# Steady passes written out, pairs turned three places behind their scores, half-sized query and value tiles

## The edit

Three things are changed together. The steady bodies are no longer a loop: every one is written out, with constants for the counts. A pair is transposed three places behind its scores instead of two, with four tiles of probabilities instead of three, and the product with the values follows one place later. The room for the fourth tile is taken from the stage-A queries and values, which now hold two of the four quarters at a time. Some jobs are put at other places: the output projection of stage B (`os`) goes from the end of a body to the first place of the next, its layer norm and the transposes and projection behind it (`ln1`, `x2T`, `qc`) go one place back each. The number of pairs, matmuls and element-wise instructions stays the same. The last body's list is shifted in the same manner (left out below but for its end).

```diff
-P_RING, PT_RING = 3, 3
+P_RING, PT_RING = 4, 3
+
+LAG = 3
...
-        self.pairs = [p[1:] for p in carried]
-        self.ready = len(self.pairs)
-        self.waiting = [("AV", name, p // 2 - 1, stream) for name, p, stream in self.pairs[:1]]
...
-        if 0 <= g - 2 < len(pairs):
-            self.steps.append(("T",) + pairs[g - 2])
-        if self.ready <= g < len(pairs):
-            self.steps.append(("X",) + pairs[g])
-        self.steps.extend(self.waiting)
-        self.waiting = []
-        if 0 <= g - 2 < len(pairs):
-            name, p, stream = pairs[g - 2]
+        self.pairs = dict(enumerate((p[1:] for p in carried), -len(carried)))
+        self.places = 0
+
+    def score(self, *pair):
+        self.pairs[self.places] = pair
+        self.steps.append(("S",) + pair)
+
+    def advance(self, jobs):
+
+        g, pairs, steps = self.places, self.pairs, self.steps
+        if g - 1 in pairs:
+            steps.append(("R",) + pairs[g - 1])
+        steps.extend(jobs)
+        if g - LAG in pairs:
+            steps.append(("T",) + pairs[g - LAG])
+        if g in pairs:
+            steps.append(("X",) + pairs[g])
+        if g - LAG - 1 in pairs:
+            name, p, stream = pairs[g - LAG - 1]
             if p % 2:
-                self.waiting = [("AV", name, p // 2, stream)]
+                steps.append(("AV", name, p // 2, stream))
+        self.places += 1
...
-    head = [dma("k", "C"), ln("ln1"), job("x1T"), job("mask")]
+
+    late = [job("os", 0, "c")] * bool(carried)
+    head = [dma("k", "C"), job("x1T"), job("mask")]
     after = {
-        ("A", 0): [job("ks"), dma("save", "B"), job("k", 1)],
-        ("A", 1): [job("qs"), dma("q", "B"), job("q", 1), job("x2T")],
-        ("A", 2): [job("qc"), dma("q", "C"), job("v", 0)],
-        ("A", 3): [job("k", 2), job("q", 2), io("value_c")],
+        ("A", 0): late + [job("ks"), dma("save", "B"), ln("ln1"), job("k", 1)],
+        ("A", 1): [job("qs"), dma("q", "B"), job("q", 1)],
+        ("A", 2): [job("x2T"), job("v", 0)],
+        ("A", 3): [job("qc"), dma("q", "C"), job("k", 2), job("q", 2), io("value_c")],
...
-        ("C", 7): os * closed,
+        ("C", 7): [],
...
     if not closed:
-        for k in range(g, g + 3):
-            line.advance(k, [])
+        for _ in range(LAG + 1):
+            line.advance([])
...
-            carried = [("S", name, p, NEXT[stream]) for _, name, p, stream in before.pairs[-2:]]
+            carried = [("S", name, p, NEXT[stream]) for _, name, p, stream in before.pairs[-LAG - 1:]]
...
-        q0 = sb("q0", [P, PAIRS, TOK])
+        q0 = sb("q0", [P, PAIRS // 2, TOK])
...
-        v0 = sb("v0", [P, TT, INNER])
+        v0 = sb("v0", [P, TT, INNER // 2])
...
-        def bodies(eng):
+        def bodies():
...
-            with eng.Fori(0, BATCH - 4) as it:
-                late = Body({"x": it + 3, "a": it + 2, "b": it + 1, "c": it})
-                loop = Body({"x": it + 4, "a": it + 3, "b": it + 2, "c": it + 1, "m": it}, late, body.end)
-                assert len(loop.pairs) % P_RING == 0 and len(loop.banks) % 2 == 0
-                yield loop
-            late = Body({"x": BATCH - 1, "a": BATCH - 2, "b": BATCH - 3, "c": BATCH - 4})
-            yield Body({s: BATCH - n for s, n in LAST.items()}, late, body.end)
+            for n in range(4, BATCH):
+                body = Body(dict(zip("xabcm", range(n, -1, -1))), body)
+                yield body
+            yield Body({s: BATCH - n for s, n in LAST.items()}, body)
...
-                    q, k = q0[:, p, :], k0_ctx[:, p, :]
+                    q, k = q0[:, p % 4, :], k0_ctx[:, p, :]
...
-                                h = 4 * quad + 2 * j + e
+                                h = 4 * (quad % 2) + 2 * j + e
...
-                    nc.vector.tensor_copy(v0[:, :, i * D:(i + 1) * D], ps).then_inc(taken[name], 1)
+                    nc.vector.tensor_copy(v0[:, :, i % 2 * D:(i % 2 + 1) * D], ps).then_inc(taken[name], 1)
```

More of the change, by code:

```diff
@@ L134, in schedule @@
     line = Line(steps, carried)
-    g = line.ready
     for o in order:
         if STREAM[o[0]] in present:
[L138 to L141, removed]
+            line.score(*step("S", *o)[1:])
+            line.advance(here(after[o]))
         else:
@@ L160, in last_schedule @@
     io = lambda stream, name: ("IO", name, 0, stream)
-    steps += [dma("c", "k", "C"), ln("c", "ln1"), job("b", "x1T"), job("a", "mask")]
+    steps += [dma("c", "k", "C"), job("b", "x1T"), job("a", "mask")]
     places = [
         ("A", "a", [
-            [job("b", "ks"), dma("b", "save", "B"), job("a", "k", 1)],
-            [job("b", "qs"), dma("b", "q", "B"), job("a", "q", 1), job("c", "x2T")],
-            [job("c", "qc"), dma("c", "q", "C"), job("a", "v", 0)],
+            [job("c", "os"), job("b", "ks"), dma("b", "save", "B"), ln("c", "ln1"), job("a", "k", 1)],
+            [job("b", "qs"), dma("b", "q", "B"), job("a", "q", 1)],
+            [job("c", "x2T"), job("c", "qc"), dma("c", "q", "C"), job("a", "v", 0)],
             [job("a", "k", 2), job("a", "q", 2), io("c", "value_c")],
@@ L171, in last_schedule @@
             [job("m", "x3T"), job("a", "v", 1), job("a", "v", 2), res("m", "res3", 0)],
-            [job("a", "v", 3), res("m", "res3", 1)]]),
+            [job("m", "h", 0), res("m", "res3", 1)]]),
         ("B", "b", [
-            [job("m", "h", 0), res("c", "res2", 0)],
+            [job("a", "v", 3), res("c", "res2", 0)],
             [job("m", "h", 1), res("c", "res2", 1)],
             [job("a", "kc"), res("b", "res1", 0)],
-            [half("a", "wo"), res("b", "res1", 1), res("a", "res0", 0)],
-            [job("a", "wo"), job("a", "vc"), io("a", "save_c")],
-            [ln("a", "ln0"), job("m", "hd")],
+            [job("m", "hd"), res("b", "res1", 1), res("a", "res0", 0)],
+            [half("a", "wo"), job("a", "wo")],
+            [ln("a", "ln0"), job("a", "vc"), io("a", "save_c")],
             [job("b2", "x1T"), job("m", "h", 2)],
@@ L185, in last_schedule @@
             [job("m", "y")],
+            [],
             [job("b", "os"), job("b2", "vs")],
@@ L188, in last_schedule @@
             [job("c2", "x2T")],
-            [job("c2", "qc")],
-            [dma("c2", "k", "C"), dma("c2", "q", "C")]]),
+            [job("c2", "qc"), dma("c2", "k", "C"), dma("c2", "q", "C")]]),
         ("B", "b2", [
+            [],
             [],
@@ L197, in last_schedule @@
             [job("m2", "x3T"), res("m2", "res3", 0)],
-            [res("m2", "res3", 1)],
-            [dma("c3", "k", "C"), res("c2", "res2", 0)]]),
+            [dma("c3", "k", "C"), res("m2", "res3", 1), res("c2", "res2", 0)]]),
         ("C", "c2", [
@@ L203, in last_schedule @@
             [res("b2", "res1", 1)],
+            [job("m2", "h", 0)],
             [job("b2", "os")],
-            [ln("c3", "ln1"), job("m2", "h", 0)],
-            [job("c3", "x2T")],
-            [job("c3", "qc"), dma("c3", "q", "C"), io("c3", "value_c")],
+            [ln("c3", "ln1")],
+            [job("c3", "x2T"), job("c3", "qc"), dma("c3", "q", "C"), io("c3", "value_c")],
             [job("m2", "h", 1)]]),
@@ L215, in last_schedule @@
             [job("m3", "x3T"), res("m3", "res3", 0)],
-            [job("m3", "h", 0), res("m3", "res3", 1)],
-            [job("m3", "h", 1), res("c3", "res2", 0)]])]
+            [job("m3", "h", 0), res("m3", "res3", 1)]])]
     line = Line(steps, carried)
-    g = line.ready
     for name, stream, jobs in places:
@@ L223, in last_schedule @@
                 steps += [job("m2", "h", 2), half("m2", "y"), job("m2", "y")]
[L224 to L230, removed]
+            line.score(name, p, stream)
+            line.advance(jobs[p])
+    line.advance([job("m3", "h", 1), res("c3", "res2", 0)])
+    line.advance([job("m3", "h", 2), res("c3", "res2", 1)])
+    line.advance([job("m3", "hd")])
+    line.advance([])
     steps += [job("m4", "oc"), half("m3", "y"), ln("m4", "ln2"), job("m3", "y"), job("m4", "x3T"), ln("m3", "ln3"),
@@ L550, in _ @@
             sp.dma_start(wl2[:, :, :], wide(L1 + "lin2_w")).then_inc(w_in["mlp"], 16)
-            for body in bodies(sp):
+            for body in bodies():
                 for step in body.steps:
@@ L751, in _ @@
             pe.wait_ge(ident_ready, 1)
-            for body in bodies(pe):
+            for body in bodies():
                 for step in body.steps:
@@ L828, in evac_weighed @@
                                          scale=own[:, 0:1]).then_inc(ctx_out[s], 1)
-            for body in bodies(act):
+            for body in bodies():
                 for step in body.steps:
@@ L882, in job @@
                     bias = col["bq0"][:, 2 * i:2 * i + 2].unsqueeze(2).to_broadcast([P, DT, TOK])
-                    nc.vector.tensor_tensor(q0[:, 2 * i:2 * i + 2, :], ps, bias, ALU.add
+                    nc.vector.tensor_tensor(q0[:, 2 * (i % 2):2 * (i % 2) + 2, :], ps, bias, ALU.add
                                             ).then_inc(taken[name], 1)
```

(6 more changed lines are left out.)

## What the kernel has to compute

```python
def attention(q, k, v, mask):              # 16 heads
    s = einsum('bqhd,bkhd->bhqk', q, k) / sqrt(dh)
    p = softmax(where(mask, very_negative, s), axis=-1)
    return einsum('bhqk,bkhd->bqhd', p, v)

# stage A: D 256, inner width 1024, dh = 64
o = attention(x @ Wq + bq, ctx @ Wk + bk, ctx @ Wv + bv, mask_a)
x = layernorm(o @ Wo + bo + x) * gamma + beta
# stage B: dh = 16, all from x
x = layernorm(x + attention(x @ q_w + q_b, x @ k_w + k_b, x @ v_w + v_b, mask_b) @ o_w + o_b) * g1 + b1
# stage C: dh = 16, keys and values from ctx
x = layernorm(x + attention(x @ cq_w + cq_b, ctx @ ck_w + ck_b, ctx @ cv_w + cv_b, None) @ co_w + co_b) * g2 + b2
# feed-forward, 1024 wide
x = layernorm(x + relu(x @ lin1_w + lin1_b) @ lin2_w + lin2_b) * g3 + b3
```

## The kernel as it stood

| what | value |
|---|---|
| time, median of three | 2006.66 us |
| the profiled execution's own time | 2005.85 us |
| its span in the trace | 2004.1 us |
| TensorE busy | 1876.5 us (94%) |
| TensorE weight loads | 1443.8 us (72%) |
| VectorE busy | 1327.3 us (66%) |
| ScalarE busy | 1194.2 us (60%) |
| GpSimd busy | 984.2 us (49%) |
| mean granted TensorE clock | 0.984 |
| instructions | 42839 |

### One profiled run, no edit

How to read it: one execution, slowest core, us unless ns; L and a number is a source line. 1 busy time by engine, 2 the same in 40 slices (tenths; PEclk the granted TensorE clock), 3 DMA queues, 4 the chain that set the end, 5 groups by cost and what they waited for, 6 DMA issues and landing times.

```text
span 2004.1 us, 42839 instructions
## 1 busy us (share of the span) xinstructions
PE 1876.5 (94%) x12608; PEld 1443.8 (72%) x12608; DVE 1327.3 (66%) x5194; ACT 1194.2 (60%) x3985; POOL 984.2 (49%) x1014
## 2 busy tenths in 40 slices
PE   8899999999999999999999998999999999998887
PEld 6677777677777777777677776777777777776566
DVE  3565776666667676665766767666676766757773
ACT  3373756566565665656656566665656656555762
POOL 2252646445464554645536464454645535454743
PEclk9999999999999999999999999999999999999999
DMA  8344252261622507134161522616225181444520
GB/s 214 71 74 74 55 84 39 56 101 34 101 40 57 83 34 123 34 66 58 47 110 34 80 43 56 101 34 105 36 64 75 34 123 34 66 68 74 80 43 11
DMA packets 147557, 135.94 MB, mean 68 GB/s; under 512 B 23424, under 2 KB 142976, under 8 KB 147328
## 3 DMA queue, kind: packets, MB, share of 16 engines
q1 hardware_dynamic: 144208, 132.97, 37.4%
q10 hardware_dynamic: 3120, 0.01, 0.1%
HBM read 90.99 MB, written 41.94 MB: 66 GB/s over the span
## 4 chain that ended last, share of the span: by engine, by line
PE 64%; issue 18%; POOL 9%; DVE 5%; ACT 2%; DMA 0%; POOLq 0%; DVEq 0%; ACTq 0%
PE ps_gd L574 27%; PE ps_t L711 10%; PE ps_ga L574 9%; PE ps_s L694 9%; POOL prob L1064 7%; PE ps_av L736 5%; PE ps_av L745 4%; DVE prob L973 2%; PE ps_ga L580 1%; DVE res_ln L931 1%; POOL res_ln L1052 1%; ACT k_ctx L788 1%; DVE stats_ln L934 1%; DVE res_ln L949 1%; ACT prob L801 0%
## 5 line engine op out<-in xcount | busy, mean ns | idle before, releaser
L1064 POOL TENSOR_TENSOR prob<-prob,recip 128x512 f32<-128x512 f32 x768 | 789.2, 1048 | 881.1 <-DVE recip L984 879.9
L801 ACT ACTIVATE prob<-prob,ext 128x256 f32<-128x256 f32 x1536 | 758.1, 501 | 15.8 <-DVE ext L973 15.8
L808 ACT ACTIVATE prob_t<-ps_t 128x512 f32<-128x512 f32 x384 | 229.0, 596 | 460.7 <-PE ps_t L711 460.2
L711 PE MATMUL ps_t<-ident,prob 128*128 128x128 f32 x3072 | 413.3, 276 | 30.1 <-POOL prob L1064 18.3
L711 PEld LDWEIGHTS ps_t<-ident,prob 128*128 128x128 f32 x3072 | 357.2, 142 | 82.0 <-POOL prob L1064 24.7
L989 DVE COPY prob_t<-ps_t 128x512 f32<-128x512 f32 x384 | 262.3, 683 | 174.5 <-PE ps_t L711 170.2
L801 ACT ACTIVATION_READ_ACCUMULATOR prob<-prob,ext 128x1 f32 x1536 | 297.7, 194 | 0.0
L973 DVE CUSTOM_DVE_ANT_0 prob<-ps_s,mask_a 128x256 f32<-128x256 f32 x512 | 186.7, 421 | 116.0 <-PE ps_s L694 113.0
L973 DVE CUSTOM_DVE_ANT_0 prob<-ps_s,mask_b 128x256 f32<-128x256 f32 x512 | 187.4, 419 | 62.2 <-PE ps_s L694 62.0
L973 DVE CUSTOM_DVE_ANT_0 prob<-ps_s,zero 128x256 f32<-128x256 f32 x512 | 185.6, 418 | 24.7 <-PE ps_s L694 24.4
L694 PE MATMUL ps_s<-k_ctx,q 64*128 64x256 f32 x1024 | 149.5, 411 | 11.0 <-ACT k_ctx L788 5.4
(11 more groups left out here) (87 smaller groups left out, 2551.3 us busy)
## 6 DMA issues: line engine op xcount, KB each, us to landing
k_B<-k_parts_B SPq DMA_DIRECT2D x128, 128.0 KB, 5.1
q_B<-q_parts_B SPq DMA_DIRECT2D x128, 128.0 KB, 9.4
k_C<-k_parts_C SPq DMA_DIRECT2D x120, 128.0 KB, 4.5
q_C<-q_parts_C SPq DMA_DIRECT2D x120, 128.0 KB, 4.9
k_parts_C<-k_hl SPq DMA_DIRECT2D x16, 512.0 KB, 3.0
k_parts_B<-k_hl SPq DMA_DIRECT2D x16, 512.0 KB, 3.0
q_parts_B<-q_hl SPq DMA_DIRECT2D x32, 256.0 KB, 2.4
q_parts_C<-q_hl SPq DMA_DIRECT2D x32, 256.0 KB, 11.5
```

Of the source, the lines that this page charges most:

```text
L711: last = nc.tensor.transpose(two(ps_t[e])[:, kt, qt * P:(qt + 1) * P], src[:, e, qt, kt * P:(kt + 1) * P], ident[:, :])
L801: last = nc.scalar.activation(tile, tile, ACT.Exp, bias=ext[:, slot, e, t:t + 1], scale=-1.0, accum_out=sums[:, slot, e, t:t + 1])
L808: nc.scalar.activation(prob_t[:, body.slot(step, PT_RING), 0], two(ps_t[0]), ACT.Copy).then_inc(pt_act[s], 1)
L1064: nc.gpsimd.tensor_tensor(rows, rows, recip[:, slot, e].unsqueeze(2) .to_broadcast([P, TT, TOK]), ALU.mult).then_inc(normed[s], 1)
```

## Forecast, written ahead of the run

TensorE was taken to bound the kernel, leaving its 128 us of idle time and slow stretches to win. From 2006.7 us, less 22, 8 and 8, plus 6, came 1975 us, range 1958 to 1990 us.

## Timing with the edit

Faster: a run takes 3.0% less time than it did.

| | before | after |
|---|---|---|
| time, median | 2006.78 us | 1944.68 us |
| span of the profiled execution | 2004.1 us | 1943.4 us |
| TensorE busy | 1876.5 us | 1853.8 us |
| TensorE idle (span less busy) | 127.6 us | 89.6 us |
| mean granted TensorE clock | 0.984 | 0.992 |

The ratio is 0.9703, with a 95% interval of 0.9681 to 0.9726: 62 us less. The time of before is that of its four runs together.

A forecast was written before the change was run, and what follows sets the result against it.

The forecast's parts named there:

- The loop's turn is the surest part, 22 us: At the first transposes of a body TensorE idles 2.0 us in each of 11 turns; written-out bodies save 22 us.
- Slow matmuls behind half of the turns, 8 us: The eight matmuls behind some turns run slower; 1.5 us for half of the turns, 8 us in all, should go.
- The third place: 13 us less, 5 us back, net 8 us: Transposes' 18.3 us of waits for GpSimd's probabilities shrink by 13 us; part returns as waits for evacuations; net gain 8 us.
- Against it, 6 us of new waits for the evacuations: Output projections of A, B and C stand close behind needed evacuations; two more 0.3 us waits a body cost some 6 us.
- The strongest way to a slower end: Instruction stalls or B's late output projection delaying C's queries: 3 us or more in sixteen bodies, ending at 2015 us; slower 0.05.

## Looking back

### Why the prediction was wrong

The direction was right, the size was not: 1975 us (1958 to 1990) was predicted, 1944.7 us measured. The sum took 22 us for the loop's turns, 8 us for slow matmuls behind them, 8 us for the third place, and gave 6 us back.

**The main cause.** TensorE sets the time, and the 62 us are idle time and half-clock time taken from it: in the profiled executions 38.0 us of idle and 22.7 us of busy time went. Three things that lean on each other did it: no turns, other work put where TensorE would wait at a pass's start, and a third place between scores and transposes. The kernels that stand between give the account; the distance is the number of places from a pair's scores to its transposes, and busy and idle time are TensorE's in the profiled execution:

| steady passes | jobs at the passes' start | distance | time | busy | idle |
|---|---|---|---|---|---|
| loop | old places | two | 2006.8 us | 1876.5 us | 127.6 us |
| written out | old places | two | 1996.3 us | 1873.3 us | 122.8 us |
| written out | new places | two | 1976.6 us | 1871.1 us | 101.1 us |
| loop | new places | three | 2013.4 us | 1874.1 us | 136.5 us |
| written out | new places | three | 1944.7 us | 1853.8 us | 89.6 us |

Writing out gave 10.5 us, the new places 19.6 us more, nearly all of it idle time, and the third place with its fourth tile the last 31.9 us, more than half of it busy time. With the loop kept, the two others together cost 6.7 us. So the loop costs 10.5 us in the old arrangement and 68.8 us in the new one.

**"The loop's turn is the surest part, 22 us."** This step failed as it was put. The turns' 21.9 us of idle TensorE vanished, but with only the steady passes written out the kernel gained 10.5 us, because at the start of each steady pass the key projection of stage B then waited 1.70 us for ScalarE's copy of x1; the waits of this kind grew from 3.6 to 22.4 us. ScalarE was finishing its exponentials, and the turn had given it the time. Idle time that nothing releases was read as time on top of the rest, where it covered a dependency. The proof: with the steady passes written out and one projection of 1.8 us moved ahead of the key projection, the kernel took 1976.9 us instead of 1996.3 us, and the wait was gone from the steady passes. With the loop kept, the same move brought 6 us. The change holds such a filler, the output projection of stage B (`os`) at the start of the next pass. The prediction saw it only as a possible new wait. With it, the written-out kernel at distance two took 1976.6 us, the same as with the other filler, and its waits for this copy are down to 3.0 us; so the new places gain mainly by filling this wait.

**"Slow matmuls behind half of the turns, 8 us."** The cost was real, and its size at the turns about right: of the seven half-clock stretches in ten steady passes six lay at turns, about 10 us at 1.7 us each. But they were not the turns' own. Written out with all else as before, ten passes held nine, four of them behind the 1.70 us wait for ScalarE. Written out with the new places at distance two they held seven, all at one projection behind two waits of 0.67 and 1.14 us that lie close together; such a pass takes 119.5 us, one with none 117.84 us. The Trainium skill, "TensorE: Matmul & The Clock Gate", section "Part 1: The HAM clock gate", says that the throttled state is the default and that activity releases it; the stretches behind turns and clustered waits agree with that.

**"The third place: 13 us less, 5 us back, net 8 us."** This is the term that was most mis-sized: put back to distance two and three tiles, with all else as after, the kernel took 1976.6 us, 31.9 us more. The part that was priced, the waits, was not far off: 17.6 us of waits for GpSimd returned over the whole run, those for VectorE at scores and transposes fell by 4.2 us, and TensorE's idle time grew by 11.5 us against the 8 us of the sum. The part that was put at nothing is the larger one: TensorE's busy time grew by 17.3 us, as the mean granted clock fell from 0.992 to 0.985 and the time at half clock rose from 32.5 to 61.7 us, of which half is lost: 14.6 us more, an estimate. In ten steady passes, seven stretches against none are 12 us, and a pass that has none is still 1.25 us longer than after (117.84 against 116.59 us), 12.5 us in ten, of which waits for GpSimd are 7.3 us and longer waits for the scores 4.0 us. The two are the whole difference of the ten passes, 24.5 us (1190.5 against 1166.0 us). The other 7 us or so of the medians lie in the first and last passes and between executions, and were not taken apart. At distance three the products with the values fall between the two waits, which fills 1.0 us there; that this is why the stretches went is argued from the timelines and not shown by a run of its own.

**"Against it, 6 us of new waits for the evacuations."** They did not come: the waits for the contexts of B went from 4.4 to 0.7 us, those for the contexts of C from 3.4 to 1.3 us, and the output projection of A waited for its contexts 1.4 us in the whole run, against 0.7 us. In a steady pass 1.0 to 1.6 us of other work stand on TensorE between a product and the projection that needs it.

**"The strongest way to a slower end": stalls for instructions in written-out passes, or the late output projection holding up stage C.** Neither is in the trace: the steady passes of after repeat every 116.59 us, and among TensorE's waits none is for the queries of stage C. The price given for it does not add up either: 3 us in each of sixteen bodies are 48 us, which over the 1975 us of the sum end at 2023 us and not at 2015 us.

**Not settled.** What exactly brings a half-clock stretch was not isolated. With a lone pause of 1.3 us at the start of eleven passes the kernel took 1961.8 us, and its ten steady passes held no stretch; the waits of a pass at distance two, the same in every pass, brought one in seven of ten passes. Turns of 4.2 us had one at each, turns of 2.0 us at six of eleven. Nor was it tried why a turn takes 2.0 us in one program and 4.2 us in another. The third place was not run without its fourth tile, nor with the old places, so the shares of these are open.

### What to carry to other kernels

An idle gap that nothing releases is worth its length only if the next dependency is already met: before counting it as gain, move every later start up by the gap and look at what each other engine is doing at that moment, here ScalarE with four exponentials to go. Where an engine is the bottleneck, write down what stands on it between a producer and its consumer, and place independent work there; in the written-out kernels at distance two the clock fell most often behind two short waits next to each other, so such a pair is a first candidate. Parts of a change that lean on each other must be measured in combination as well: here two of the three together took 2013.4 us, slower than none with 2006.8 us, and all three 1944.7 us. And where the granted clock of the bottleneck engine drops behind its waits, a wait may cost more than its length: price the busy time too, not the idle time alone.

### What the runs showed of the hardware

A turn of the loop took TensorE 2.0 us in the kernel before and 4.2 us with the loop kept and the other changes made. On VectorE the turn of before is longer, as its timeline shows between two passes:

```profile
1122.91 0.69 DVE L989 COPY prob_t<-ps_t 128x512 f32<-128x512 f32 x1 [0.16 <-issue]
1128.51 0.74 DVE L949 TENSOR_SCALAR res_ln<-res_ln,mv_ln,rstd_ln 128x256 f32<-128x256 f32 x2 [4.90 <-issue]
```

The queues that bring instructions moved 132 and 97 packets in the kernel before, 2.95 MB, and 106 and 94, 2.51 MB, with only the steady passes written out (as in the kernel after), though that program text is longer: the loop saved no fetching. The Trainium skill, "Runtime: NRT & Kernel Launch", section "Instruction fetch mechanics", says that a taken branch whose target lies outside the window of two pages makes the engine stall until the page of its target is fetched. The idle time at every turn, and its absence in the written-out passes, agree with that; that the 2.0 and 4.2 us are such fetches is not shown by any run.

A wait of TensorE can cost its length and a slower clock behind it: with 28.8 us between the spans of distance two and three, 11.5 us are idle time and 17.3 us busy time, with 61.7 against 32.5 us at half clock. A lone pause of 1.3 us in each of ten steady passes cost 14.1 us in all and no clock.

With no turn and no half-clock stretch the program is very regular: twelve steady passes of the kernel after start 116.58 to 116.61 us apart.
